# A graph kernel's edge sort in bfloat16 pairs, with ScalarE writing the bias ahead of the edge product

## What was changed

The sort works on all 32 tiles of a pass at once, in bfloat16. Key and logit are each split into three bfloat16 parts, so the sort product has 300 columns instead of 128, and its operands trade places; the result is packed, and three small products turn it back. Operands that were broadcast along their last dimension are stored as pairs of equal values, so that the last dimension of each is two elements with step one. The rank one-hot is made by VectorE in one comparison, where ScalarE made it by two ramps. Sums over blocks are folded in halves. The bias product is gone: ScalarE copies a float32 bias row into the bank, and the feature product adds to it. The counting stage ahead of the loop uses the pairs too.

```diff
+        def in_pairs(t):
+            return t.rearrange("p t (c w) -> p t c w", w=2)
+        def pairs_over(row, many):
+            pairs = row.rearrange("p (c w) -> p c w", w=2)
+            return pairs.unsqueeze(1).to_broadcast([P, many, row.shape[1] // 2, 2])
+        def over_pairs(two, wide):
+            return two.unsqueeze(2).to_broadcast([P, two.shape[1], wide // 2, 2])
...
-                    v.tensor_tensor(here[g % 2][:], hi_f[:, g * L:(g + 1) * L].unsqueeze(2).to_broadcast([P, L, NB]),
-                                    iota_b[:].unsqueeze(1).to_broadcast([P, L, NB]), ALU.is_equal).then_inc(here_ready, 1)
+                    v.tensor_tensor(in_pairs(here[g % 2][:]), pairs_over(iota_b[:], L),
+                                    over_pairs(hi_two[:, g * L:(g + 1) * L, :], NBP), ALU.is_equal).then_inc(here_ready, 1)
...
+            slot = sb("slot", [P, TILES, P], BF16, ctx)
+            tagged = sb("tagged", [P, TILES, 3, 2, NBP], BF16, ctx)
...
+                        pe.wait_ge(o["seeded"], p * TILES + (kk + 2))
+                    y = banks[kk % EB][:, 0:D + 2]
                     f0 = kk % (2 * EB)
-                    mm(y, feats[:, f0 * P:(f0 + 1) * P], w_edge[:], start=True, stop=False)
-                    mm(y, ones_bf[:], b_parts[:], start=False, stop=True).then_inc(o["y_ready"], 1)
+                    mm(y, feats[:, f0 * P:(f0 + 1) * P], w_edge[:], start=False, stop=True, skip_group_check=True
+                       ).then_inc(o["y_ready"], 1)
...
                     for t in tiles:
-                        ins = mm(SORT, tagged[u][:, t, :, :].rearrange("p f b -> p (f b)"), slot[u][:, t, :], start=(t == 0),
+                        at = u * L + t
+                        ins = mm(SORT, slot[:, at, :], tagged[:, at, :, :, :].rearrange("p n f b -> p (n f b)"), start=(t == 0),
                                  stop=(t == L - 1), skip_group_check=True)
...
+                def turn_rows(w, u):
+                    pe.wait_ge(o["packed"], w * U + (u + 1))
+                    for n in range(3):
+                        ins = mm(TURNED, sorted_bf[:, n, :], ident_bf[:], start=(n == 0), stop=(n == 2), skip_group_check=True)
+                    ins.then_inc(o["turned"], 1)
...
+                        for u, first in enumerate((4, 12)):
+                            if first <= kk < first + 4:
+                                sort(p, u, tuple(range((kk - first) * 4, (kk - first) * 4 + 4)))
+                        if kk in (9, 17):
+                            turn_rows(p, (9, 17).index(kk))
...
-                    for t in range(c * EB, (c + 1) * EB):
-                        ins = s.activation(slot[u][:, t, :], iota_one[:], ACT.Abs, bias=rank[u][:, t:t + 1], scale=-1.0)
-                    ins.then_inc(o["far_ready"], 1)
-                    act.wait_ge(o["far_ready"], g * (L // EB) + (c + 1))
-                    near = slot[u][:, c * EB:(c + 1) * EB, :]
-                    ins = s.activation(near, near, ACT.Relu, bias=1.0, scale=-1.0)
...
+                def seed(p, kk):
+                    act.wait_ge(o["logit_ready"], p * TILES + (kk - EB + 1 + LOG0))
+                    s.copy(banks[kk % EB][:, 0:D + 2], b_edge[:]).then_inc(o["seeded"], 1)
+                def narrow(p):
+                    act.wait_ge(o["hf_ready"], p + 1)
+                    act.wait_ge(o["tagged_ready"], p + 1)
+                    for u in range(U):
+                        ins = s.copy(hb[:, u * L:(u + 1) * L, 0:NB], hf[:, u::U, 1:L + 1].rearrange("p b t -> p t b"))
+                    ins.then_inc(o["hb_ready"], 1)
...
+                def pack(w, u):
+                    act.wait_ge(o["sorted"], w * U + (u + 1))
+                    s.copy(sorted_bf[:].rearrange("p n c -> p (n c)"), SORT).then_inc(o["packed"], 1)
+                def keep_rows(w, u):
+                    act.wait_ge(o["turned"], w * U + (u + 1))
+                    act.wait_ge(rows_out, w * (U * 16) + (u + 1) * 16)
+                    s.copy(out_rows[u][0:N2, :], TURNED).then_inc(o["rows_ready"], 1)
...
+                    for kk in range(TILES):
+                        seed(p, kk + AHEAD)
+                        if kk in (8, 16):
+                            pack(p, (8, 16).index(kk))
+                        if kk in (10, 18):
+                            keep_rows(p, (10, 18).index(kk))
+                        if kk == 10:
+                            keep_triangle(p)
                         if kk in node:
                             node[kk](p)
-
-                narrow(0, 0)
-                keep_triangle(0)
+                        if kk == 6:
+                            narrow(p)
...
+                def find(p, at):
+                    dve.wait_ge(o["tri_ready"], p)
+                    v.tensor_tensor(hf[:, :, 1:L + 1].rearrange("p (b u) t -> p b u t", u=U),
+                                    hi_f[:, bass.ds(at, TILES)].rearrange("p (u t) -> p u t", u=U).unsqueeze(1).to_broadcast([P, NB, U, L]),
+                                    iota_bt[:].rearrange("p b (u t) -> p b u t", u=U), ALU.is_equal).then_inc(o["hf_ready"], 1)
+                def totals(p, n):
+                    wide = L // 2 >> n
+                    if n == 0:
+                        wait_alone(dve, (o["hf_ready"], p + 1))
+                        low, high = hf[:, :, 1:wide + 1], hf[:, :, wide + 1:L + 1]
+                    else:
+                        wait_alone(dve, (o["folded"], p * 2 + n))
+                        low, high = fold[:, :, 0:wide], fold[:, :, wide:2 * wide]
+                    v.tensor_tensor(fold[:, :, 0:wide], low, high, ALU.add).then_inc(o["folded" if n < 2 else "tot_ready"], 1)
...
+                def mask(p):
+                    wait_alone(dve, (o["scanned"], p + 1))
+                    v.tensor_tensor(upto[:, :, 1:L + 1], upto[:, :, 1:L + 1], hf[:, :, 1:L + 1], ALU.mult).then_inc(o["masked"], 1)
+                HALF_NB = NB - NB // 2
+                FOLDS = ((0, NB // 2, HALF_NB), (0, HALF_NB // 2, HALF_NB - HALF_NB // 2))
+                LEFT = HALF_NB - HALF_NB // 2
+                def fold_blocks(p, n):
+                    wait_alone(dve, (o["masked"], p * 3 + n + 1))
+                    lo, many, hi = (U * m for m in FOLDS[n])
+                    v.tensor_tensor(upto[:, lo:lo + many, 1:L + 1], upto[:, lo:lo + many, 1:L + 1], upto[:, hi:hi + many, 1:L + 1],
+                                    ALU.add).then_inc(o["masked"], 1)
+                def rank_of(p):
+                    wait_alone(dve, (o["masked"], p * 3 + 3))
+                    with nc.allow_low_precision(reason="one whole number; those over 128 only have to stay over it"):
+                        v.tensor_reduce(rank[:].rearrange("p (u t) -> p u t", u=U),
+                                        upto[:, 0:LEFT * U, 1:L + 1].rearrange("p (b u) t -> p u t b", u=U), AX.X, ALU.add
+                                        ).then_inc(o["ranked"], 1)
+                def rank_pairs(p):
+                    wait_alone(dve, (o["ranked"], p * 2 + 1))
+                    v.tensor_copy(rank_two[:], rank[:].unsqueeze(2).to_broadcast([P, TILES, 2])).then_inc(o["ranked"], 1)
...
+                def slots(p):
+                    wait_alone(dve, (o["ranked"], p * 2 + 2), (o["sorted"], p * U + U))
+                    v.tensor_tensor(in_pairs(slot[:]), pairs_over(one_up[:], TILES), over_pairs(rank_two[:], P), ALU.is_equal
+                                    ).then_inc(o["slot_ready"], 1)
+                def key_pairs(p, at):
+                    v.tensor_copy(key_two[:], key[:, :, bass.ds(at, TILES)].unsqueeze(3).to_broadcast([P, 3, TILES, 2])
+                                  ).then_inc(o["keys_ready"], 1)
...
+                    v.tensor_tensor(in_pairs(tagged[:, :, n, 0, :]), in_pairs(hb[:]), over_pairs(key_two[:, n, :, :], NBP), ALU.mult)
...
+                def split_logits(w, at):
+                    wait_alone(dve, (o["logit_ready"], w * TILES + LOG0))
+                    v.tensor_tensor(r_rest[:], r_cur[:], r_cur[:].bitcast(BF16)[:, 1::2], ALU.subtract).then_inc(o["parts_ready"], 1)
+                    v.tensor_copy(r_all[:, bass.ds(at, TILES)], r_cur[:])
+                    v.tensor_copy(r_two[:, 0, :, :], upper(r_cur))
+                    wait_alone(dve, (o["parts_ready"], w * 2 + 1))
+                    v.tensor_copy(r_two[:, 1, :, :], upper(r_rest))
+                    v.tensor_tensor(r_two[:, 2, :, :], r_rest[:].unsqueeze(2).to_broadcast([P, TILES, 2]), upper(r_rest), ALU.subtract
+                                    ).then_inc(o["parts_ready"], 1)
+                    wait_alone(dve, (o["parts_ready"], w * 2 + 2))
+                def tag_logits(w, n):
+                    ins = v.tensor_tensor(in_pairs(tagged[:, :, n, 1, :]), in_pairs(hb[:]), over_pairs(r_two[:, n, :, :], NBP), ALU.mult)
...
+                    split_logits(p, at)
+                    for kk in range(TILES):
+                        edge(p, kk)
```

(157 more changed lines are left out.)

216 lines of the change are left out of this document (76 added, 140 removed).

## The program it belongs to

```python
# layer 0: messages from the sources, summed per node, then an MLP
messages = concat([x[src], edge_attr_64]) @ W_message
agg = segment_sum(messages, dst)
h = layer_norm(relu(agg) + x); x = _layernorm(x + layer_norm(x + mlp3(h)))
# layer 1: attention over the edges
h = leaky_relu(x @ w_W + w_b, 0.2)
edge_h = leaky_relu(edge_attr_128 @ ew_W + ew_b, 0.2)
e_ij = concat([h[src], h[dst], edge_h]) @ a_W + a_b      # target is src, neighbour is dst
alpha = softmax of e_ij over the edges of one target
x = _layernorm(x + leaky_relu(segment_sum(alpha * h[dst], src)))
```

## Baseline

| | before |
|---|---|
| median time, us | 5524.31 |
| profiled execution: its time / its span, us | 5526.28 / 5524.5 |
| busy share of the span: TensorE, VectorE, ScalarE, GpSimd | 78%, 71%, 42%, 68% |
| stretch 1200 to 2600 us (edge loop): TensorE, VectorE, ScalarE, GpSimd busy, us of 1400 | 1317.00, 1074.86, 637.55, 1025.75 |
| granted TensorE clock in that stretch | 0.96 |
| stretch 3070 to 5500 us (attention): TensorE, GpSimd busy, us of 2430 | 1586.83, 1696.96 |

### Profiler output for the unedited kernel

How to read it: one execution, slowest core, us unless ns; L and a number is a source line. 1 busy time by engine, 2 the same in 40 slices (tenths; PEclk the granted TensorE clock), 3 DMA queues, 4 the chain that set the end, 5 groups by cost and what they waited for, 6 DMA issues and landing times. The chain is left out here.

```text
span 5524.5 us, 101149 instructions
## 1 busy us (share of the span) xinstructions
PE 4330.9 (78%) x22059; PEld 3294.8 (60%) x22060; DVE 3899.9 (71%) x11577; ACT 2322.5 (42%) x6380; POOL 3768.5 (68%) x3676
## 2 busy tenths in 40 slices
PE   5499999999999999999999466666766677666672
PEld 3367777777777777777776345555555555545551
DVE  8777777777777777777777556666666666666665
ACT  0144444444444444444444134444444444444444
POOL 0277777777777777777777067777777777777773
PEclk8599999999999999999999678988888888898886
DMA  1255555555555555555556344444444444444442
GB/s 41 60 159 151 153 148 153 148 153 148 154 149 152 149 152 149 152 149 152 149 152 135 73 115 104 105 105 105 105 104 106 104 104 104 104 107 104 104 105 72
DMA packets 571245, 682.46 MB, mean 124 GB/s; under 512 B 367172, under 2 KB 402286, under 8 KB 570956
## 3 DMA queue, kind: packets, MB, share of 16 engines
q0 software_dynamic: 173520, 471.96, 33.7%
q1 hardware_dynamic: 382716, 196.39, 13.5%
q10 hardware_dynamic: 14976, 13.69, 0.7%
HBM read 653.36 MB, written 27.45 MB: 123 GB/s over the span
## 5 line engine op out<-in xcount | busy, mean ns | idle before, releaser
L584 POOL DMA_INDIRECT rows<-in_x,picked x1785 | 1963.8, 1100 | 735.0 <-issue 530.8
L1373 POOL DMA_INDIRECT nbr<-nodetab,nbr_idx x1760 | 1666.5, 947 | 598.1 <-issue 522.7
L1403 PE MATMUL bank<-nbr,w 128*128 128x258 f32 x3520 | 1124.1, 474 | 187.5 <-ACT w L1449 187.2
L630 PE MATMUL bank<-rows,hot 128*128 128x320 f32 x3570 | 1237.9, 446 | 3.4 <-DMA rows<-in_edge 2.0
L615 PE MATMUL bank<-w_edge,feats 128*128 128x258 f32 x3264 | 1035.5, 402 | 182.7 <-DVE unused L926 163.1
L1435 ACT ACTIVATE w<-off,logit 128x128 f32<-128x128 bf16 x1760 | 562.1, 390 | 1195.0 <-DVE logit L1488 1116.5
L1403 PEld LDWEIGHTS bank<-nbr,w 128*128 128x128 f32 x3520 | 773.2, 230 | 422.8 <-ACT w L1449 294.2
L926 DVE SCALAR_TENSOR_TENSOR unused<-bank,a_relu 128x258 bf16<-128x258 f32 x1632 | 671.7, 421 | 301.6 <-PE bank L616 284.9
L630 PEld LDWEIGHTS bank<-rows,hot 128*128 128x128 f32 x3570 | 591.1, 198 | 249.9 <-issue 36.1
L1394 PE MATMUL bank<-ident,w 128*128 128x128 f32 x1760 | 310.4, 303 | 531.9 <-ACT w L1435 530.3
L615 PEld LDWEIGHTS bank<-w_edge,feats 128*128 128x128 f32 x3264 | 545.0, 198 | 305.1 <-DVE unused L926 182.4
(11 more groups left out here) (297 smaller groups left out, 4994.5 us busy)
## 6 DMA issues: line engine op xcount, KB each, us to landing
feats<-in_edge SPq DMA_DIRECT2D x408, 256.0 KB, 2.9
rows<-in_edge SPq DMA_DIRECT2D x255, 128.0 KB, 3.0
rows<-in_x,picked POOLq DMA_INDIRECT x1785, 3.1
nbr<-nodetab,nbr_idx POOLq DMA_INDIRECT x1760, 2.8
rows<-in_edge SPq DMA_DIRECT2D x153, 160.0 KB, 3.3
nbr_idx<-nbr_all SPq DMA_DIRECT2D x440, 2.0 KB
nodetab<-tab ACTq DMA_DIRECT2D x52, 129.0 KB, 2.8
x_blk<-in_x SPq DMA_DIRECT2D x52, 128.0 KB, 2.2
```

The lines of the kernel that those rows point to most:

```text
L584: pool.indirect_dma_start(out=rows[:, s, 0:D], out_offset=None, in_=a["x"], in_offset=bass.IndirectOffsetOnAxis(ap=picked[h][:, s:s + 1].b ...
L630: ins = mm(S_PS, hot[j % HR][:, s - STARTS[j], :], rows[:, s, :], start=(s == 0), stop=(s == SA - 1), skip_group_check=True)
L1373: pool.indirect_dma_start(out=nbr[:, u * GC + k, :], out_offset=None, in_=nodetab, in_offset=bass.IndirectOffsetOnAxis(ap=nbr_idx[u][:, k: ...
L1403: ins = mm(O_PS[u % 2][:, 0:HW], w[:, u * GC + k, :], nbr[:, u * GC + k, :], start=(k == 0), stop=(k == GC - 1))
```

## Forecast, written ahead of the run

GpSimd's 37 calls were to set an edge-loop pass of 52 to 53 us, about 2.4 us less on each of 51 passes, 122 us; the counting stage perhaps 10 more. Forecast 5,395 us, range 5,300 to 5,500.

## Measured

Change in run time: +11.3%.

The kernel became slower: 6150.55 us median (6146.42 to 6153.53) against 5525.52 us for the kernel before beside it, a ratio of 1.1133 with a 95% interval of 1.1121 to 1.1145. The prediction was 5,395 us, range 5,300 to 5,500.

What follows compares the result with a forecast made beforehand.

Steps and rivals of the forecast that it cites:

- GpSimd keeps its 37 calls and sets a pass of 52 to 53 us.: Edge-stage loop: 35 gathers and two writes get no cheaper and bound each pass, saving about 2.4 us a pass.
- the 3.7 us a pass of waiting for indices: Edge-stage loop before the change: GpSimd's wait for picked indices, beside 51.7 us a pass for gathers and writes.
- The strongest way to the other side: Edge-stage loop: pairs at the old rate, VectorE 9 us more, a pass 56.5 us, kernel 5,595 us; slower 0.15.
- TensorE's share: Edge-stage loop: dropping 32 bias products saves 3.2 us a pass, the sort product 3.7; turning back costs 0.3.
- 48.5 us for TensorE alone: Edge-stage loop: the time a pass would need if TensorE alone set it, after its savings.
- The seeds: Edge-stage loop: ScalarE drops its slot ramps and takes 32 bias copies a pass of some 0.38 us each.
- slack of two products: Edge-stage loop: ScalarE's seeds sit in the bank's round, but with room of two products.
- The pairs: Edge-stage loop: 16-bit pairs at twice the rate of 972 ns per 784 elements would leave contending VectorE time about unchanged.
- the prediction had 10: Counting stage before the loop: the same pairs give back perhaps 10 us.

## Looking back

### Why the prediction was wrong

**Main cause: waits for a write, moved ahead of the step that feeds the engine that does the write.** GpSimd ends each pass with the write of the second sorted group, after all 35 gathers. Before the change VectorE (`place`) waited for it at step 27 and ScalarE (`keep_rows`) at step 28, both behind step 19, where VectorE hands GpSimd its next indices. The change put them at steps 9 and 18, in front of it. So GpSimd stood still for 19.5 us a pass, and a pass took 68.3 us for 55.1. With VectorE's wait alone put back to step 27 the kernel took 5747.3 us, and with ScalarE's at step 28 as well 5625.8: 525 of the 625 us lost. Putting only the bias product back left 6142.4.

**"GpSimd keeps its 37 calls and sets a pass of 52 to 53 us."** This step, that GpSimd's calls alone set the pass, is the one that failed. It took GpSimd's calls as a floor under the pass and asked nothing about what hands GpSimd its work. In the changed kernel the calls sum to 48.7 us and the ring around them adds 19.6. The prediction had the 3.7 us a pass of waiting for indices in hand and took it for slack; the changed order in `body` turned it into 19.5. Nor do the calls set the pass once the waits and the bias product are put back: 37 calls of about 1.087 us and 0.3 us between them are 51.3 us, and a pass takes 57.7. The strongest way to the other side was also the wrong one: it had the pairs run at the old rate, and they did not.

**TensorE's share.** The prediction had the sort product 3.7 us a pass cheaper and the turning back 0.3 dearer. By the rows of TensorE that held. With both waits and the bias product put back, the sort products were busy for 143.0 us in the 24.3 passes of 1200 to 2600 us, 5.9 us a pass, where they were for 246.8 us in 25.3 passes, 9.7 us; the turning back took 0.7. But these records overlap others, and TensorE's busy time as a whole fell only from 52.0 to 50.8 us a pass (1317.0 and 1234.1 us in that stretch), at the same mean clock of 0.96. Its idle time grew from 3.3 to 6.8 us a pass: it waits for logits 5.8 us where it was 3.3. So a pass became 2.4 us longer, 57.7 for 55.3. The prediction's 48.5 us for TensorE alone took the savings in full and left the waits out.

**The seeds.** The prediction had ScalarE's bias copies cost TensorE nothing, with a "slack of two products". They do not cause the loss, but they do cost time: with only VectorE's wait moved, the bias product in their place is 56 us faster, and with both moved 25 us (5600.3 for 5625.8). With both waits moved, the granted clock in 1200 to 2600 us is 0.91 with the seeds and 0.96 with the product, and the node-sum product takes 467 ns against 447: TensorE gets idle time for the products it loses and a lower clock with it. That this takes their time back is read from these rows and was not isolated.

**The pairs.** Right: 1,600 elements in 989 ns, and 800 in 575 ns in the counting stage, where 784 took 974. The Trainium skill's page "VectorE: DVE Perf Modes", section "The perf-mode tier table", has a two-tensor operation run at twice its float32 rate when all is 16-bit and in SBUF; the trace agrees. In the counting stage one operand was float32 before and both were broadcast; the type and the pairs were changed together, and which of them brought the rate was not isolated. The scan gained nothing by 16 bits: 3.62 us for 1,666 elements, where it took 1.91 for 833. The counting stage gave 35 us where the prediction had 10. VectorE gained nothing in the loop by it, since it also took over the rank one-hot and three times the tags: 43.7 us busy a pass against 42.4.

**What stays open.** With both waits and the product put back the kernel is still 1.5% over the one before, about 83 us, although TensorE has a little less to do. In the profiled runs its loop is 118 us longer (2916.4 against 2798.8 us from the first gather to the last), of which the shorter counting stage hides 29. Halving the scan and the rank one-hot changed nothing (5609.7), and shortening VectorE's standstill at the turn of the loop made it slower (5630.1). The trace shows where it lies, in TensorE's longer waits for logits (5.8 us a pass for 3.3); its passes swing between 55.61 us at a clock of 1.00 and 60.18 at 0.91, but the mean clock is that of the kernel before. Why VectorE's logits come later is not shown. What would take those waits away, such as another spread of VectorE's work over the 32 steps, was not tried.

### What to carry to other kernels

When a change moves a wait to an earlier step of an in-order engine, follow it all the way round: who releases it, what that engine must do first, and which later step of the waiting engine feeds it. An engine whose calls almost fill a pass has a floor only if its work is handed out before anyone waits for its last call. And the wait with the largest number may be downstream: TensorE's 341 us for the seeds became 296 us for VectorE when the seeds were gone, and the time did not move.

### What the runs showed of the hardware

A gather's length depends on what VectorE is doing when it begins. With both waits moved, a gather that began 0.22 us after the start of a 16-bit scan of 1,666 elements (3.62 us) took 4.16 us, until the one-hot behind the scan was about done. With the product back as well, those that began 0.12 to 0.14 us ahead of the scan took 0.95. With the scan in halves of 1.89 us the longest gather took 2.43 us. The float32 scan of the kernel before acts alike (VectorE, then GpSimd):

```profile
1512.82 1.91 DVE L894 TENSOR_TENSOR_SCAN upto<-keep,hf 128x833 f32<-128x833 bf16 x1
```

```profile
1512.81 0.94 POOL L584 DMA_INDIRECT rows<-in_x,picked  x1 [0.30 <-issue]
1514.05 1.43 POOL L584 DMA_INDIRECT rows<-in_x,picked  x1 [0.30 <-issue]
```

From 1200 to 2340 us, every gather of this kernel that began from 0.10 us before to 0.02 us after the start of a scan took 0.94 or 0.95 us, and the next one, which began 1.16 to 1.27 us into the scan, took 1.42 to 1.49; beside the 16-bit half scan those that began 1.10 to 1.14 us in took 1.51 to 1.54. So the moment at which the gather begins and the length of the scan count, and a difference between the two types does not show. The Trainium skill's page "GPSIMD Engine Reference", section "8. Key points", has GpSimd share its SBUF interfaces with VectorE and contend with instructions of two SBUF inputs; the held gathers of both kernels agree, and the gathers that began ahead of the scan or together with it were not held.

The granted TensorE clock was lower where TensorE waited most: the mean over 1200 to 2600 us is 0.96 before and 0.87 after, where 1.00 is 2.4 GHz and 0.50 is 1.2, and the node-sum product takes 472 ns against 446 with not a column more. It does not go by the sum of the waits alone: with both waits and the product put back the clock is 0.96 with 146.1 us of waiting for logits, where the kernel before has 83.0, and with VectorE's third key tag moved to step 31 as well it is 0.94 with 147.5. Within a 60.18 us pass of the kernel with both waits and the product put back it was 0.77 in the 10 us from 1431 to 1441, behind TensorE's waits of 2.5 and 1.6 us and with one of 1.8 in it.
